# Last stage of a vision tower on one core: its order laid out tile by tile, the shift row added by GpSimd, the experts chosen once for ten tiles

### What does this kernel compute?

```python
def _L1_attn_ref(x, gru_wih, ..., w_beat, norm_g, norm_b, w_mix, bn_g, bn_b):
    ...
    comb = jnp.concatenate([gru_out, attn_out], axis=-1)
    beat = jnp.einsum('kij,kbtj->kbti', w_beat, comb)
    thr = layer_norm(beat + x[None], norm_g[:, None, None, :], norm_b[:, None, None, :])
    merged = jnp.moveaxis(thr, 0, 2).reshape(B, T, 4 * D)
    out = jnp.einsum('ij,btj->bti', w_mix, merged)
    return layer_norm(out + x, bn_g, bn_b)

def _L1_ffn_ref(hidden_states, gate_w, w1, b1, w2, b2, sw1, sb1, sw2, sb2):
    ...
    scores = jax.nn.softmax(xf @ gate_w.T, axis=-1)
    topk_w, topk_i = jax.lax.top_k(scores, K)
    topk_w = topk_w / (topk_w.sum(-1, keepdims=True) + 1e-20)
    combine = jnp.zeros((T, E), xf.dtype).at[jnp.arange(T)[:, None], topk_i].add(topk_w)
    h1 = jax.nn.relu(jnp.einsum('th,ehf->tef', xf, w1) + b1)
    eo = jnp.einsum('tef,efh->teh', h1, w2) + b2
    y = jnp.einsum('te,teh->th', combine, eo)
    shared = jax.nn.relu(xf @ sw1 + sb1) @ sw2 + sb2
    return (y + shared).reshape(x.shape)
...
    h = h + _L1_attn_ref(_layernorm(h, axis=-1), ...)
    h = h + _L1_ffn_ref(_layernorm(h, axis=-1), ...)
```

### What was edited?

The lists of the last stage are written anew for TensorE, ScalarE and VectorE, with single tiles or single first layers as their unit where pairs were. The matmul that added the shift row in each tile's mix is gone: the shift row is now made on all 128 partitions, copied once, and GpSimd adds it to the input rows of each pair ahead of the mix, into the tile `xe`, which later holds the transposed inputs. The choice of experts and the shares run once, for all ten tiles, after the logits of the last pair; the table of the exponential is loaded by a small instruction of its own. VectorE's additions of the experts' outputs go by the lot of two passes. The arithmetic is otherwise the same. In the diff, which is cut, the removed lines of the three lists are left out; they stand in the kernel above.

```diff
-                    nc.gpsimd.memset(first[:], 0.0).then_inc(S["pool"], 1)
-                    nc.gpsimd.memset(shift_row[:], 0.0).then_inc(S["pool"], 1)
                     nc.gpsimd.memset(xw[:, NTOK:WCOLS], 0.0).then_inc(S["xw_pad"], 1)
-                    pool.wait_ge(S["pool"], 2)
-                    nc.gpsimd.memset(first[0:1, :], 1.0).then_inc(S["pool"], 1)
                     nc.gpsimd.tensor_copy(ident16[:], ident[0:TW, 0:TW]).then_inc(S["mask"], 1)
...
-            ROUTES = (range(0, 6), range(6, TILES))
+            ROUTES = (range(0, TILES),)
...
-                    for p, pair in enumerate(pairs):
-                        at = slice(pair.start, pair.stop)
-                        pool.wait_ge(s_mn, pair.stop)
+                    def with_shift(p):
+                        pool.wait_ge(S["shift_sb"], 1)
+                        at = slice(2 * p, 2 * p + 2)
+                        nc.gpsimd.tensor_tensor(xe[:, p * PAIR:(p + 1) * PAIR].rearrange("p (t d) -> p t d", d=D), x1[:, at, :],
+                                                shift_row[:].unsqueeze(1).to_broadcast([P, 2, D]), ALU.add).then_inc(F["shifted"], 1)
+
+                    def finish(p):
+                        at = slice(2 * p, 2 * p + 2)
+                        pool.wait_ge(s_mn, 2 * p + 2)
                         nc.gpsimd.tensor_tensor(mixed[:, at, :], mixed[:, at, :], bn_rows[:, 0, :].unsqueeze(1).to_broadcast([P, 2, D]), ALU.mult).then_inc(F["scaled"], 1)
                         pool.wait_ge(F["scaled"], p + 1)
                         nc.gpsimd.tensor_tensor(resid[:, at, :], resid[:, at, :], mixed[:, at, :], ALU.add).then_inc(F["fin"], 1)
 
+                    for n in range(0, 5):
+                        with_shift(n)
+                    for n in range(0, 5):
+                        finish(n)
+
...
-                            last = nc.tensor.matmul(ps[0:1, 7, 0:P], ncols[:, K + k:K + k + 1], wt[:, WM + k, :], start=(k == 0), stop=(k == K - 1))
+                            last = nc.tensor.matmul(ps[0:P, 7, 0:P], ncols[:, K + k:K + k + 1].to_broadcast([P, P]), wt[:, WM + k, :], start=(k == 0), stop=(k == K - 1))
...
+                    def mix(t):
+                        p = t // 2
+                        pe.wait_ge(F["wts"], 2)
+                        pe.wait_ge(F["shifted"], p + 1)
                         if p >= 2:
                             pe.wait_ge(s_mn, pairs[p - 2].stop)
-                        for t in pairs[p]:
-                            nc.tensor.matmul(mix_out(t), ident[:], x1[:, t, :], start=True, stop=False)
-                            nc.tensor.matmul(mix_out(t), first[:], shift_row[:], start=False, stop=False)
-                            pe.wait_ge(S["tht_sb"], t + 1)
-                            for k in range(K):
-                                last = nc.tensor.matmul(mix_out(t), tht[:, k, t * P:(t + 1) * P], wm[:, k, :], start=False, stop=(k == K - 1))
+                        nc.tensor.matmul(mix_out(t), ident[:], xe[:, t * P:(t + 1) * P], start=True, stop=False)
+                        pe.wait_ge(S["wm"], 1)
+                        pe.wait_ge(S["tht_sb"], t + 1)
+                        for k in range(K):
+                            last = nc.tensor.matmul(mix_out(t), tht[:, k, t * P:(t + 1) * P], wm[:, k, :], start=False, stop=(k == K - 1))
                         last.then_inc(S["mix"], 1)
 
...
+                    def first_layer(n):
+                        p, e = firsts[n]
+                        if e == E:
+                            pe.wait_ge(F["xt"], p + 1)
+                        if n == 0:
+                            pe.wait_ge(s_thr, TILES)
+                            pe.wait_ge(F["w"], 64)
+                        if n >= 4 and n % 2 == 0:
+                            pe.wait_ge(F["h1_sb"], n - 2)
+                        nc.tensor.matmul(first_out(n), w1[:, e, :], xe[:, p * PAIR:(p + 1) * PAIR], start=True, stop=True).then_inc(F["h1"], 1)
...
                     def second_layers(i):
                         half, t = passes[i]
+                        if i == 0:
+                            pe.wait_ge(s_mn, TILES)
+                            pe.wait_ge(S["tht_sb"], TILES)
...
+                    beat(0)
+                    beat(1)
                     shifts()
+                    for n in range(2, 6):
+                        beat(n)
                     turned(0)
+                    beat(6)
+                    constants()
+                    turned(1)
+                    turned(2)
+                    beat(7)
+                    turned(3)
+                    beat(8)
+                    beat(9)
                     mix(0)
                     mix(1)
+                    turned(4)
                     mix(2)
+                    mix(3)
+                    turned(5)
+                    turned(6)
+                    mix(4)
+                    turned(7)
+                    turned(8)
+                    for n in range(5, 8):
+                        mix(n)
                     inputs_turned(0)
+                    turned(9)
                     logits(0)
+                    for n in range(0, 4):
+                        first_layer(n)
                     inputs_turned(1)
+                    mix(8)
+                    mix(9)
+                    for n in range(4, 8):
+                        first_layer(n)
                     logits(1)
+                    first_layer(8)
+                    first_layer(9)
+                    for n in range(0, 3):
+                        second_layers(n)
                     inputs_turned(2)
+                    second_layers(3)
                     logits(2)
                     inputs_turned(3)
+                    first_layer(10)
+                    first_layer(11)
+                    inputs_turned(4)
                     logits(3)
+                    first_layer(12)
+                    first_layer(13)
                     logits(4)
+                    for n in range(14, 29):
+                        first_layer(n)
                     shares_turned(0)
+                    first_layer(29)
+                    first_layer(30)
                     base(0)
+                    second_layers(4)
                     shares_turned(1)
+                    second_layers(5)
+                    shares_turned(2)
+                    second_layers(6)
+                    second_layers(7)
                     base(1)
+                    shares_turned(3)
+                    second_layers(8)
+                    second_layers(9)
+                    for n in range(31, 34):
+                        first_layer(n)
+                    second_layers(10)
                     base(2)
+                    second_layers(11)
+                    first_layer(34)
+                    second_layers(12)
+                    first_layer(35)
+                    second_layers(13)
+                    first_layer(36)
+                    second_layers(14)
+                    first_layer(37)
+                    first_layer(38)
+                    base(3)
+                    first_layer(39)
+                    first_layer(40)
+                    second_layers(15)
+                    for n in range(41, 44):
+                        first_layer(n)
+                    second_layers(16)
+                    first_layer(44)
+                    for n in range(17, 20):
+                        second_layers(n)
+                    shares_turned(4)
+                    base(4)
 
...
+                    def shift():
+                        act.wait_ge(S["shift_mm"], 1)
+                        nc.scalar.copy(shift_row[:], ps[0:P, 7, 0:P]).then_inc(S["shift_sb"], 1)
...
+                    def exp_table():
+                        nc.scalar.activation(idle[:], ident[:, 0:1], ACT.Exp).then_inc(S["table"], 1)
...
                     thread_rows(0)
+                    thread_rows(1)
                     thread_root(1)
                     evacuate(0)
+                    thread_rows(2)
+                    thread_rows(3)
                     thread_root(2)
                     evacuate(1)
+                    constants()
+                    thread_rows(4)
+                    thread_rows(5)
                     thread_root(3)
                     evacuate(2)
+                    evacuate(3)
+                    thread_rows(6)
+                    thread_rows(7)
+                    mixed_root(0)
+                    thread_root(4)
+                    evacuate(4)
+                    mixed_rows(0)
+                    thread_rows(8)
                     mixed_root(1)
+                    evacuate(5)
+                    evacuate(6)
                     input_root(0)
                     mixed_rows(1)
+                    evacuate(7)
                     input_rows(0)
+                    thread_rows(9)
                     mixed_root(2)
                     input_root(1)
                     inputs_turned(0)
```

(139 more changed lines are left out.)

174 lines of the change are left out of this document (32 added, 142 removed).

### Where does the old version spend its time?

The page is one execution under the profiler, slowest core; times in us unless marked ns, Lnnn a source line. Parts: engine busy times, 40 slices in busy tenths (PEclk is TensorE's granted clock), DMA queues, the critical chain, the costliest instruction groups (busy, mean ns, idle before and its releaser), DMA issues. The chain is left out here.

```text
span 641.2 us, 25147 instructions
## 1 busy us (share of the span) xinstructions
PE 560.6 (87%) x10842; PEld 501.3 (78%) x10842; DVE 474.3 (74%) x1413; ACT 414.1 (65%) x760; POOL 31.1 (5%) x54
## 2 busy tenths in 40 slices
PE   2697768659999999999999897899999999975897
PEld 2465524549999999999999676789999888974786
DVE  2348878778999888888888798667777767653367
ACT  3173686368788888888887722467777774695440
POOL 0000000020100000000000000001011010011000
PEclk9998759669999999999999999799999999988799
DMA  9900410401111111111111300200000002000000
GB/s 211 328 12 2 148 55 2 100 4 50 39 48 47 39 47 47 47 47 47 38 47 49 116 3 1 65 2 4 4 4 3 3 4 76 2 1 1 1 17 22
DMA packets 37151, 28.58 MB, mean 45 GB/s; under 512 B 3728, under 2 KB 34113, under 8 KB 37089
## 3 DMA queue, kind: packets, MB, share of 16 engines
q1 hardware_dynamic: 35734, 26.79, 14.5%
q10 hardware_dynamic: 1354, 0.92, 0.7%
HBM read 16.01 MB, written 1.96 MB: 28 GB/s over the span
## 5 line engine op out<-in xcount | busy, mean ns | idle before, releaser
L1209 PE MATMUL moe_ps<-moe_xm,expert_halves 128*128 128x74 f16 x3072 | 120.1, 200 | 7.1 <-DVE moe_xm L1367 7.0
L1209 PEld LDWEIGHTS moe_ps<-moe_xm,expert_halves 128*128 128x128 f16 x3072 | 113.2, 99 | 8.2 <-DVE moe_xm L1367 6.5
L1296 ACT ACTIVATE moe_gates<-moe_ps,expert_scale 128x1184 f32<-128x1184 f32 x64 | 79.9, 1249 | 17.1 <-PE moe_ps L1223 16.4
L1217 PE MATMUL moe_ps<-moe_state,expert_halves 128*128 128x74 f16 x1984 | 76.9, 196 | 0.0
L1007 ACT COPY moe_ps<-expert_bias 128x1184 f32<-128x1184 f32 x64 | 73.5, 1149 | 2.1
L1217 PEld LDWEIGHTS moe_ps<-moe_state,expert_halves 128*128 128x128 f16 x1984 | 70.8, 97 | 0.0
L1376 DVE SCALAR_TENSOR_TENSOR moe_terms<-moe_gates 128x592 f32<-128x592 f32 x64 | 49.6, 774 | 6.7 <-ACT moe_gates L1296 1.8
L1223 PE MATMUL moe_ps<-moe_state,expert_halves 128*128 128x74 f16 x992 | 43.7, 196 | 0.0
L1385 DVE SCALAR_TENSOR_TENSOR moe_hf<-moe_gates 128x296 f32<-128x296 f32 x64 | 29.9, 468 | 17.7 <-ACT moe_gates L1304 17.7
L1304 ACT ACTIVATE moe_gates<-moe_gates 128x296 f32<-128x296 f32 x64 | 29.2, 457 | 14.2 <-DVE moe_gates L1379 14.2
L1223 PEld LDWEIGHTS moe_ps<-moe_state,expert_halves 128*128 128x128 f16 x992 | 37.5, 97 | 0.0
(11 more groups left out here) (395 smaller groups left out, 1289.4 us busy)
## 6 DMA issues: line engine op xcount, KB each, us to landing
hs<-moe_state SPq DMA_DIRECT2D x32, 148.0 KB, 2.2
moe_later<-moe_state SPq DMA_DIRECT2D x32, 148.0 KB, 2.2
front_region<-in_x_dram SPq DMA_DIRECT2D x6, 576.0 KB, 12.2
gates_f<-in_L_ffn_Wi_dram SPq DMA_DIRECT2D x1, 2048.0 KB, 21.1
gates_f<-in_L_ffn_Wh_dram SPq DMA_DIRECT2D x1, 2048.0 KB, 21.8
rel_pos_scores<-front_second SPq DMA_DIRECT2D x2, 528.0 KB, 3.4
front_second<-rel_pos_scores SPq DMA_DIRECT2D x8, 128.0 KB, 2.7
tail_w<-in_L_ffn_w_dram SPq DMA_DIRECT2D x2, 512.0 KB, 4.4
```

The lines of the kernel that those rows point to most:

```text
L1209: last = nc.tensor.matmul(dst, wgt[0][:, ex, q, :], rhs[k], start=False, stop=False, skip_group_check=True)
L1217: nc.tensor.matmul(dst, wgt[1][:, ex, q, :], state[:, 1 - s, 0, ex, :], start=False, stop=False, skip_group_check=True)
L1296: nc.scalar.activation(gates[:, g, :, 0:G, :].rearrange("p e q n -> p e (q n)"), ps[:, g * EG:(g + 1) * EG, 0:G * N], ACT.Tanh, scale=scal ...
```

### How long did it take before?

| | |
|---|---|
| median of 3 runs | 640.57 us (639.63 to 642.0) |
| profiled execution, its own time | 642.97 us |
| its span in the profile | 641.2 us |
| PE busy over the span | 560.6 us (87%) |
| DVE busy | 474.3 us (74%) |
| ACT busy | 414.1 us (65%) |
| POOL busy | 31.1 us (5%) |
| mean granted TensorE clock | 0.936 |

### What did the forecast say?

The prediction took the end to hang on TensorE, not full because of order. Its sum was 2.2 + 8.3 + 2.5 + 4 - 5 = 12 us, giving 628.5 us, range 620 to 637 us.

### What happened to the run time?

The edit saved 3.2% of the run time.

The changed kernel takes 620.98 us (median of 4 runs, 616.92 to 622.5) against 640.47 us before (median of 4 runs): a ratio of 0.9683, 95% interval 0.9633 to 0.9733; the medians differ by 19.5 us. The forecast was 628.5 us with a range of 620 to 637 us, so the direction held, the gain was larger than the 12 us of the sum, and the time lies 1 us inside the lower end of the range.

The account below looks back on a forecast made before the run.

Parts of the forecast that it names:

- Where TensorE loses time: Last stage, 580 to 600 us: win back 8.3 us of TensorE idle time and 2 to 3 us of low clock.
- The reason given for the idle time: Last pair's third norm, measured at 590.18 us behind the first choice of experts, delays the last logits to 606.39 us.
- The last logits near 587 us: Last stage: with the last norm no longer behind a choice, last logits come near 587 us, against 606.39 us before.
- The shift matmuls, 2.2 us: Mixes on TensorE: ten shift matmuls of 0.22 us go, 2.2 us saved, as GpSimd adds the row early.
- The last four passes of second layers: End of stage: spreading them among first layers cuts 7.4 us before VectorE's end to about 3.5, a gain of 4.
- The give-back of 5 us: Last stage: 5 us lost to additions waiting for all ten tiles' shares and to new waits in single-tile lists.
- the way to 645 us: Strongest opposite case: single choice leaves TensorE waiting for shares, then banks, at low clock; end about 645 us; slower 0.06.

Follow-up runs that it names:

- the kernel with its third gap shortened: Kernel before, with the last pair's third norm measured ahead of the first choice and six relus ahead of the exponentials: ratio to before 0.9953, stage 103.1 us.
- the kernel with its first gap changed: Kernel before, with the factors and rows of the fourth pair's threads ahead of the second pair's mixed norm work: ratio to before 0.9981, stage 105.1 us.

### Why the direction was right and the gain was larger than forecast

The main cause of the 19.5 us is the order of the lists of TensorE, ScalarE and VectorE in the last stage, with their units and waits. With the order of the kernel after, but the shift matmuls back on TensorE and the experts chosen in two lots as before, the stage took 88.6 us, against 106.9 us before and 87.7 us after: 18.4 of 19.2 us. The timed ratios, 0.9748 for that kernel and 0.9683 for the whole change, agree in the main, with intervals that overlap. The order works by TensorE's idle time. In the stage TensorE was not busy for 15.5 us before and 3.4 us after (12.1 us less). It also ran at half clock behind each of its three long waits before (3.7, 2.75 and 5.54 us), which lost about 6.2 us, and never after. Work itself accounts for the last 0.9 us.

Point by point:

- Where TensorE loses time: right in kind, too small in extent. The forecast read two windows, 580 to 600 us, with 8.3 us of idle time and 2.5 us of low clock. These were there and went. But the stage had 15.5 us of idle time and 6.2 us of half clock in all. The 3.7 us wait between 561.7 and 566.0 us, with the half clock to 570 us behind it, stood outside the windows that were read. This is the term that was mis-sized: 10.8 us counted, 18.3 us measured (12.1 + 6.2).
- The reason given for the idle time, the last norm's measurement behind the first choice of experts: only a part. Moving it forward in the kernel before, with six relus ahead of the exponentials, shortened the stage by 3.9 us in its trace and the kernel by 0.5% in timing. What held TensorE at 594.68 us were relus of first layers that stood in ScalarE's list behind a root that waited for VectorE (1.64 us), a table load (1.28 us), the exponentials and the rows of the last pair. The first gap had the same shape, thread rows behind mixed rows; moving these rows and their factors forward shortened the stage by 1.8 us in its trace, with a timed interval that reaches no change.
- The last logits near 587 us: they came at 578.24 us, 50 us into the stage in place of 75 us.
- The shift matmuls, 2.2 us: with them back on TensorE the stage was 1.1 us longer. TensorE was busy 1.9 us more and idle 0.8 us less, so a part of this work filled a wait.
- The last four passes of second layers, said to be done at 631.05 us, 7.4 us before VectorE's end, with 4 us to gain by spreading them: this reading was wrong. At 631.05 us the four passes before them ended; the last four ended at 635.5 us, 2.9 us before the end. After the change the last pass ended 3.0 us before the end, so this distance did not shrink. The 7.4 us are the stretch from where the chain of waits leaves TensorE to the end, and TensorE worked through most of it. That stretch became 4.8 us (611.12 to 615.90), but TensorE's own idle time at the end went only from 2.0 to 1.2 us, and this is in the 12.1 us above.
- The give-back of 5 us for the single choice and for new waits: it did not come. With two lots again the stage took 87.5 us against 87.7. The single choice ends at 586.6 us, until when TensorE has first layers to do; its longest wait in the whole stage is 0.74 us. For the same reason the way to 645 us, TensorE waiting for shares and then for banks at a low clock, did not open: the one wait that came with the shares is 0.46 us.

The sum of 12 us thus came as near as it did partly by luck. Its idle time and clock were 7.5 us too small and its give-back 5 us too large, while the 4 us for the last passes were not there as a term of their own and the shift matmuls were worth about 1 us in place of 2.2.

The Trainium skill, page "TensorE: Matmul & The Clock Gate", section "What's actually happening", says that a clock gate sets TensorE's rate by how busy the engine has been lately, with 1.2 and 2.4 GHz as its two levels. The traces agree: 0.50 of the full clock behind the long waits, 1.00 over the whole stage once they were gone. The forecast had 2.5 us for the clock on 8.3 us of idle time; measured, it was 6.2 us on 12.1 us.

What stays open: how the 18.4 us of the order divide among its places. Two places changed singly in the kernel before gave 3.9 and 1.8 us in their traces, and each left other gaps; the new order takes all of them away together. Two lots of choices with additions that begin as soon as the first lot is done, 5.9 us ahead of the second, were not tried. And with the exponentials ahead of the relus in the kernel after, four of five runs took 3.7 to 4.5 us longer than the traced one, which is not explained.

### What carries over to other kernels?

When several engines run in-order lists, list every gap of the pacing engine over the whole stage with what ended it, and only then price the change; the two windows that look worst hold only a part. Check in an engine's own timeline which of its instructions is really the last, as a chain of waits leaves the engine earlier. Look behind each gap for a low granted clock and price it with the gap. In a list, put small instructions that feed the pacing engine (here the relus that free PSUM banks) ahead of any instruction that must wait for a third engine, and load an activation table where the engine would wait anyway.

### What did the runs show of the hardware?

- The clock does not fall behind every gap of a given length. Behind a gap of 2.75 us it was 0.50 before; in the kernel with its third gap shortened, one gap of 2.75 us was followed by six pieces in 2.90 us and the next one, of 2.75 us as well, by six in 1.53 us. Behind the same first gap of 2.81 us the half clock cost about 1.7 us in one execution and 3.1 us in another. In the kernel with the exponentials ahead of the relus a gap of 2.52 us passed at 1.00. Where 3.7 us of idle time was cut into five pieces of 0.50 to 1.14 us, the clock stayed at 1.00.
- The table load for the exponential took 1.28 us, and the next activation began with its end (576.43 + 1.28 = 577.71, begun at 577.72). The Trainium skill, page "ScalarE: Activation LUTs", section "What ACT_TABLE_LOAD costs", gives about 1283 ns for the load and about 1380 ns more for a drain, at every switch to another set of functions. The trace agrees on the load; of the drain it shows nothing, as ScalarE was busy with a copy to 576.41 us (576.04 + 0.37). The two lines are these, from ScalarE's timeline after:

```profile
576.43 1.28 ACT L2374 ACT_TABLE_LOAD   x1
577.72 0.20 ACT L2374 ACTIVATE tail_idle<-ident 128x1 f32<-128x1 f32 x1
```

- The start of the stage differed by up to 5.8 us between executions of code that is the same up to there (531.5 us before, 525.7 us in the kernel with its first gap changed), which is as much as some of the effects above. A stage's own length leaves this out, but it still holds what the clock did in that execution, such as the 1.4 us behind the first gap.
